# Wide-head attention in one block, transposed softmax sums, and the ternary feed-forward layer in one block

## The chip, the cores and the metric

The kernel runs on one core of a Trainium2 chip. The metric is the device time of one execution in microseconds (us); runs shown are medians of three. Five engines run their own instruction streams and meet at semaphores: TensorE (PE, with its weight loads shown apart as PEld), VectorE (DVE), ScalarE (ACT), GpSimd (POOL) and SyncE (SP), which here only issues DMAs.

## The reference

A decoder of four levels runs over x of shape (4, 512, 256). Each level is three sublayers, each of the form x = x + f(layernorm(x)). Cut to the ones that the change touches:

```python
# L0_attn: rotated q and k, one head of width 256, causal
q, k = rope(q), rope(k)
y = softmax(where(causal, (q @ k.T) / sqrt(256), -inf)) @ v
# L1_xattn: one head of width 256 over the context, output read transposed
x = softmax((xn @ Wq + bq) @ (ctx @ Wk + bk).T / sqrt(256)) @ (ctx @ Wv + bv)
y = swapaxes(x, 1, 2).reshape(b, s, d) @ Wo + bo
# L1_ffn: ternary weights
h = gelu(x @ ternary(W_fc).T)                      # (512, 1024)
y = layernorm(h, ln_w, ln_b) @ ternary(W_proj).T
# L3_xattn: masked keys
k = relu(ctx @ W.T + b) * D
y = softmax(where(key_mask, -1e30, relu(xn @ W.T + b) @ k.T)) @ ctx
# L0_xattn, L1_attn, L3_attn: 16 heads of width 16
y = concat_heads(softmax(q @ k.T * scale) @ v) @ Wo
```

## The kernel before

The four batches are done one after the other, in two loops: an early one of nine sublayers (L0, L1 and L2, the last of them only with the routing part of L2_ffn), run four times, then the expert layer for all batches, then a late one (L3), run four times. A batch is 512 rows, held as NT = 4 tiles of 128 rows (`x`) and, normalised and transposed, as columns (`xc`, or `xc_parts` where it is split into a high and a low part). Inside one iteration the sublayers follow each other strictly: each is one or several **blocks**. A block (`net.block()`, L113 to L124) gives every engine a list of instructions; all engines have to finish it before the next begins. Within a block the order on an engine is the order in which the code is written, and semaphores order the engines among each other.

Where a sublayer's last additions to x are made, VectorE works out the statistics of the next sublayer's norm tile by tile (`behind_tile`), POOL takes the root (`roots`), VectorE normalises, PE turns the tile (`turn_rest`, with two unneeded products before each tile that keep it busy) and ScalarE copies it out (`copy_turned`).

- `wide_attention` serves the one-head sublayers. Its caller runs `products` before it in a block of its own (the products of q, k and v, finished by ACT or DVE), L0_attn and L3_xattn a second small block besides (L0_attn: rotation of q and k on DVE and a scaling of q on ACT; L3_xattn: the mask's DMA, k times D, and two DVE operations on the mask). L1_xattn runs `add_output` behind it in a third block. In the attention block PE makes four score products (L475), DVE the maxima (L513 or L524; with a key mask also the multiplication by `keep`, L518), ACT the exponentials, then per tile PE turns the probabilities (L484), DVE copies them (L531), PE multiplies by v (L493) and DVE finishes (L1039, L1375 or L2315).
- `softmax_heads` serves the three sublayers with 16 heads, 12 times in all (3 sublayers, 4 batches). Behind the last pairs of heads it works off four groups: `totals` (L727) brings the softmax sums of a group onto rows by 4 products with 4 columns, DVE inverts them (L836) and spreads them (L838), `spread_inverse` (L734) turns the inverses back by 4 products with the identity, DVE scales (L842), PE projects (L741).
- `L1_ffn` runs in five blocks: a cast of the weights (L1434, L1439); eight up products in `products` with GELU on ACT (L208, L160); statistics of h and its normalisation (L1468 to L1474, POOL's root at L1462); the transposes (L1483) with high and low parts (L1490, L1497, L1500, L1506); `add_output` (L978, L990), which goes tile by tile through 16 products each.
- `ternary` quantises the weights of L1_ffn once, at the start of the program.

A float32 product shows as two instructions in the trace (L208, L475, L493, L734, L741), a transpose (L331, L484, L683, L1483) and an fp32r product as one.

Of the kernel before, what the change touches and what calls it, by code (L numbers as in the profile page):

```python
# [54 lines left out]
    "L1_ffn": [("fc", 2048), ("proj", 2048), ("ln_w", 8), ("ln_b", 8)],  # L55
# [387 lines left out]
def wide_attention(net, q, k, values, width, causal, finish, keep=None, gone=None, norm=None):  # L443

    masked = causal or keep is not None
    score_banks = (0, 1, 6, 7)
    with ExitStack() as ctx:
        probs = net.sbuf("probs", [P, NT, T], ctx=ctx)
        scores = net.sbuf("scores", [P, NT, T], ctx=ctx) if masked else None
        kept = net.sbuf("kept", [P, 2, T], ctx=ctx) if keep is not None else None  # L450
        probs_t = net.sbuf("probs_t", [P, 2, T], ctx=ctx)
        nmax = net.sbuf("nmax", [P, NT], ctx=ctx)
        total = net.sbuf("total", [P, NT], ctx=ctx)
        inverse = net.sbuf("inverse", [P, NT], ctx=ctx)
        span = [(t + 1) * P if causal else T for t in range(NT)]
        with net.block() as (block, sem):
            scores_done, kept_done, max_done, probs_done = sem("scores"), sem("kept"), sem("maximum"), sem("exp")
            turned_done, copied_done, out_done = sem("transposed"), sem("transpose copied"), sem("p @ v")
            inverse_done, tile_done = sem("1/sum"), sem("tile written")
            if norm is not None:  # L460
                open_norm(norm, sem, score_banks)

                @block.sync
                def _(sp):
                    wait_weights(norm, sp)

                @block.gpsimd
                def _(pool):
                    roots(norm, pool)

            @block.tensor
            def _(pe):
                def score(t):
                    for i, (a, b) in enumerate(zip(q, k)):
                        mm = pe.matmul(net.psum[:, score_banks[t], 0:span[t]], a[:, t * P:(t + 1) * P], b[:, 0:span[t]],  # L475
                                       start=i == 0, stop=i == len(q) - 1)
                    mm.then_inc(scores_done, 1)

                def turn(t):
                    pe.wait_ge(probs_done, t + 1)  # L480
                    if t >= 2:
                        pe.wait_ge(copied_done, t - 1)
                    for c in range(span[t] // P):
                        mm = pe.transpose(net.psum[:, 2 + t % 2, c * P:(c + 1) * P], probs[:, t, c * P:(c + 1) * P], net.ident)  # L484
                    mm.then_inc(turned_done, 1)

                def weigh(t):
# [4 lines left out]
                    for c in range(n):  # L492
                        mm = pe.matmul(net.psum[:, 4 + t % 2, 0:width], probs_t[:, t % 2, c * P:(c + 1) * P],  # L493
                                       values(c), start=c == 0, stop=c == n - 1)
                    mm.then_inc(out_done, 1)

                for t in range(NT):
# [6 lines left out]
                if norm is not None:  # L504
                    turn_rest(norm, pe, 0)

            @block.vector
            def _(dve):
                def maximum(t):
                    dve.wait_ge(scores_done, t + 1)  # L510
                    src = net.psum[:, score_banks[t], 0:span[t]]
# [3 lines left out]
                    if keep is not None:  # L515
                        if t >= 2:
                            dve.wait_ge(max_done, t - 1)
                        dve.tensor_tensor(kept[:, t % 2, :], src, keep, ALU.mult).then_inc(kept_done, 1)  # L518
                        dve.wait_ge(kept_done, t + 1)
                        src, mask = kept[:, t % 2, :], gone  # L520
                    else:
                        mask = net.causal[:, BANK - span[t]:BANK]

                    dve.tensor_tensor_reduce(scores[:, t, 0:span[t]], src, mask, -1.0, 3e38, ALU.add, ALU.min,  # L524
                                             nmax[:, t:t + 1]).then_inc(max_done, 1)

                def copy(t):
# [3 lines left out]
                    dve.tensor_copy(probs_t[:, t % 2, 0:span[t]], net.psum[:, 2 + t % 2, 0:span[t]])\  # L531
                       .then_inc(copied_done, 1)

                for t in range(NT):
# [2302 lines left out]
```

## Time and profile before

| | |
|---|---|
| median of 3 runs | 3905.13 us (3898.87 to 3908.40) |
| profiled execution | 3904.32 us, its span 3902.7 us |
| PE busy | 3237.0 us of the span (83%) |
| DVE busy | 1934.9 us (50%) |
| ACT busy | 1235.7 us (32%) |
| POOL busy | 405.2 us (10%) |
| mean granted TensorE clock | 0.918 |

The span is what the profile's rows cover; the time is 1.6 us more. Granted clock 1.00 is 2.4 GHz, 0.50 is 1.2 GHz. Engines overlap within a block, so the shares don't add up to the time; what counts is what each stage waits for last.

### The profile page before, as it was taken

The page shows a single profiled execution, that of the slowest core. Times are in us where ns is not written, and L with a number is a line of the kernel's source. Part 1 is how long each engine was busy: PE and PEld are TensorE (multiplying, and loading weights), DVE is VectorE, ACT ScalarE, POOL GpSimd, SP SyncE. Part 2 cuts the span into 40 slices and gives each one's busy share as a digit, 9 for nine tenths or more (in the row PEclk, how much of TensorE's full clock was granted, in tenths as well). Part 3 has the DMA queues.
Part 4 walks back from the last instruction along what each step waited for, and adds up shares of the span by engine and source line. Part 5 has one row for each costly group of instructions (what it writes and reads, how often), then busy time and mean ns, then how long its engine had stood idle before and what let it go on. Part 6 is the DMA issues. An engine that isn't in the chain of part 4 may idle for free. (4 is left out here: it accounts for less than half of the span.)

```text
span 3902.7 us, 48749 instructions
## 1 busy us (share of the span) xinstructions
PE 3237.0 (83%) x18369; PEld 2105.7 (54%) x18369; DVE 1934.9 (50%) x4653; ACT 1235.7 (32%) x2331; POOL 405.2 (10%) x405
## 2 busy tenths in 40 slices
PE   4898799779879878987978897897695889888888
PEld 2475555446554545656444565654693455555555
DVE  3664555466455556635546654563113434343343
ACT  1523235242224433321534242152232214232132
POOL 1010101110010101001110101101102010010100
PEclk9999899889989988999989898997897898998899
DMA  4000100200010010011011001102772110202011
GB/s 174 20 15 23 69 12 1 94 14 14 23 70 11 30 65 14 14 41 51 12 43 53 14 15 41 62 1 84 269 298 99 56 45 1 92 9 89 12 47 51
DMA packets 53209, 209.27 MB, mean 54 GB/s; under 512 B 4976, under 2 KB 37616, under 8 KB 41328
## 3 DMA queue, kind: packets, MB, share of 16 engines
q1 hardware_dynamic: 48128, 198.85, 13.5%
q0 software_dynamic: 1536, 4.20, 0.3%
q8 instruction: 158, 2.59, 0.3%
q10 hardware_dynamic: 3312, 3.02, 0.2%
q14 instruction: 75, 0.61, 0.0%
HBM read 186.89 MB, written 19.16 MB: 53 GB/s over the span
## 5 line engine op out<-in xcount | busy, mean ns | idle before, releaser
L799 DVE TENSOR_REDUCE nmax<-psum 128x1 f32<-128x512 f32 (+3 forms) x768 | 391.6, 551 | 162.0 <-PE psum L673 129.3
L324 POOL TENSOR_TENSOR rstd<-rstd,consts 128x1 f32<-128x1 f32 x160 | 94.4, 597 | 2017.9 <-DVE rstd L285 2017.9
L891 ACT ACTIVATE probs_odd<-psum 128x1024 f32<-128x1024 f32 x192 | 155.6, 810 | 260.7 <-PE psum L701 185.2
L108 PE MATMUL psum<-select 128*128 128x512 f32 x520 | 189.2, 479 | 51.1 <-PEq L120 51.1
L668 PE MATMUL psum<-ks,qs 64*128 64x512 f32 (+3 forms) x768 | 173.9, 447 | 62.6 <-DVE nmax L799 60.9
L1838 ACT ACTIVATE exps<-exps,nmax 128x512 f32<-128x512 f32 x256 | 183.3, 717 | 71.5 <-DVE nmax L1784 71.0
L346 ACT ACTIVATE xc<-psum 128x256 f32<-128x256 f32 x144 | 55.3, 384 | 459.0 <-PE psum L331 458.9
L1784 DVE CUSTOM_DVE_ANT_0 exps<-psum,mrows 128x512 f32<-128x512 f32 x256 | 166.1, 689 | 67.8 <-PE psum L1731 64.7
L891 ACT ACTIVATE probs_even<-psum 128x1024 f32<-128x1024 f32 x192 | 153.6, 811 | 107.6 <-PE psum L701 72.2
L668 PEld LDWEIGHTS psum<-ks,qs 64*128 64x128 f32 x768 | 75.1, 188 | 202.5 <-DVE nmax L799 122.2
L696 PE MATMUL psum<-qs,ks 64*128 64x512 f32 (+3 forms) x768 | 162.6, 415 | 6.8 <-ACT ks L857 5.9
L715 PE MATMUL psum<-probs_odd,v 128*32 128x512 f32 (+3 forms) x768 | 166.3, 512 | 0.0
L715 PE MATMUL psum<-probs_even,v 128*32 128x512 f32 (+3 forms) x768 | 166.3, 512 | 0.0
L108 PEld LDWEIGHTS psum<-select 128*128 128x128 f32 x520 | 104.2, 222 | 71.9 <-issue 56.9
L1742 PE MATMUL psum<-consts,exps 128*128 128x128 f32 x1024 | 138.9, 279 | 4.0 <-DVE arena L1792 1.5
L1742 PEld LDWEIGHTS psum<-consts,exps 128*128 128x128 f32 x1024 | 109.4, 141 | 56.1 <-ACT exps L1838 39.8
L741 PE MATMUL psum<-arena,o 128*128 128x256 f32 x384 | 130.5, 499 | 9.4 <-DVE o L842 9.4
L1753 PE MATMUL psum<-arena,v 128*64 128x512 f32 x512 | 134.8, 608 | 3.6 <-ACT arena L1851 3.2
L475 PE MATMUL psum<-k,q 128*128 128x512 f32 (+3 forms) x192 | 90.7, 635 | 53.7 <-PEq L120 53.7
L1144 PE MATMUL psum<-qkv_high,xc_parts 128*128 128x512 f32 x384 | 129.9, 414 | 0.0
L2364 PE MATMUL psum<-arena,hidden 128*128 128x256 f32 x512 | 119.6, 379 | 0.0
L2352 PE MATMUL psum<-xc,arena 128*128 128x512 f32 x256 | 114.6, 595 | 0.0
(405 smaller groups left out, 6776.9 us busy)
## 6 DMA issues: line engine op xcount, KB each, us to landing
arena<-in_w SPq DMA_DIRECT2D x23, 1028.0 KB, 5.0
arena<-in_w SPq DMA_DIRECT2D x23, 1024.0 KB, 5.4
arena<-in_pack_L_ffn SPq DMA_DIRECT2D x4, 5184.5 KB, 15.0
arena<-in_pack_L_xattn SPq DMA_DIRECT2D x4, 4744.0 KB, 15.2
arena<-in_pack_L_ffn SPq DMA_DIRECT2D x4, 4120.0 KB, 12.7
arena<-in_pack_L_attn SPq DMA_DIRECT2D x5, 2432.0 KB, 8.8
arena<-in_pack_L_attn SPq DMA_DIRECT2D x9, 1280.0 KB, 5.5
arena<-ternary SPq DMA_DIRECT2D x4, 2056.0 KB, 7.8
```

Of the source, the lines that this page charges most:

```text
L108: pe.matmul(self.psum[:, bank, :], self.select[:, 0, :], self.select[:, 0:BANK // P, :], start=True, stop=True)
L668: mm = pe.matmul(net.psum[:, bank_of(s + j), 0:w], qs[half, p, qt * P:(qt + 1) * P], ks[half, p, 0:w], start=True, stop=not causal)
L696: mm = pe.matmul(net.psum[:, 3 + 2 * (n % 2) + j, lo:T], ks[half, p, kt * P:(kt + 1) * P], qs[half, p, lo:T], start=True, stop=not causal)
L715: mm = pe.matmul(net.psum[u * PITCH:(u + 1) * PITCH, 7, lo:T], v[:, kt, 4 * g + u, :], probs((2 * g + u // 2) * steps + kt)[:, u % 2, lo:T ...
L741: mm = pe.matmul(net.psum[:, 1 + t // 2, t % 2 * D:(t % 2 + 1) * D], o[:, g, t * P:(t + 1) * P], W["wo"][:, g * D:(g + 1) * D], start=g == ...
L799: dve.tensor_reduce(nmax[:, p, qt, n % 2:n % 2 + 1], net.psum[:, bank_of(s), 0:w], AX.X, ALU.max, negate=True).then_inc(row_read, 1)
L891: act.activation(probs(n)[:, :, lo:T], net.psum[:, first:first + 2, lo:T], ACT.Exp, scale=scale).then_inc(probs_done, 1)
L1144: mm = pe.matmul(net.psum[:, 2 * slot(n) + h, :], parts[src][:, c, t * P:(t + 1) * P], w[:, j, at:at + BANK], start=c == 0 and i == 0, sto ...
L1742: mm = pe.transpose(net.psum[:, 4 + j, kt * P:(kt + 1) * P], e[:, m % ring, kt * P:(kt + 1) * P], net.ident)
L1753: mm = pe.matmul(net.psum[half, 6, :], v[:, kt, 2 * p + j, :], turned[p % 2][:, kt, j, :], start=kt == 0, stop=kt == NT - 1, tile_position ...
L1784: dve.tensor_tensor_reduce(e[:, m % ring, :], net.psum[:, 2 * (u % 2) + j, :], mrows[:, u % NT, :], -DK ** -0.5, 1e20, ALU.add, ALU.min, n ...
L1838: act.activation(e[:, m % ring, :], e[:, m % ring, :], ACT.Exp, bias=nmax[:, m % ring:m % ring + 1], scale=-1.0, accum_out=total[:, p % 2, ...
```

## The change

1. `wide_attention` takes the products, the rotation or weighing of k (and q), the attention and, for L1_xattn, the output product into one block. For L0_attn q is rotated on POOL (`settle.q`), k on DVE (`settle.k`); the scaling of q moves into the maximum's instruction. For L1_xattn the output product is made chunk by chunk (`project`), chunk 0 ahead of the last `weigh`.
2. In L3_xattn the mask's DMA is the first that SP issues, POOL makes `gone` from it, and the multiplication by `keep` is dropped.
3. In `softmax_heads` the 4-column products of `totals` and the products of `spread_inverse` become transposes, four of each per group.
4. `L1_ffn` is one block. The mean is taken off each tile as soon as its statistics are there; the root multiplies the output instead; the first four chunks are turned tile by tile. ACT writes the high part straight from PSUM and DVE the low part. The output goes chunk by chunk. The norm's offsets `ln_b` are projected once, in `ternary`, and added to x by POOL as a bias `bo`.

```diff
-def wide_attention(net, q, k, values, width, causal, finish, keep=None, gone=None, norm=None):
+def wide_attention(net, table, start, q, k, values, width, causal, finish, scale, settle=None, mask=None, output=None, norm=None):
...
+            @block.sync
+            def _(sp):
+                if mask is not None:
+                    sp.dma_start(mask.raw, mask.source).then_inc(loaded, 16)
+                fetch(start, sp)
+                wait_weights(norm, sp)
+            @block.gpsimd
+            def _(pool):
+                if mask is not None:
+                    pool.wait_ge(loaded, 16)
+                    pool.tensor_scalar(mask.gone, mask.raw.bitcast(U8), 0, MASKED, ALU.is_gt, ALU.mult).then_inc(mask_ready, 1)
+                if settle is not None and settle.q is not None:
+                    pool.wait_ge(dve_done, owner[0:len(q)].count("dve"))
+                    settle.q(pool, other_settled)
+                add_bias(start, pool, bias_done)
+                roots(norm, pool)
...
+                def project(c):
+                    src, w = output
+                    pe.wait_ge(tile_done, NT - 1 + c)
+                    for t in range(NT):
+                        mm = pe.matmul(net.psum[:, t, 0:D], src[:, c, t * P:(t + 1) * P], w[:, c * D:(c + 1) * D],
+                                       start=c == 0, stop=c == NC - 1)
...
                 for t in range(NT):
                     if t + 1 < NT:
                         turn(t + 1)
+                    if t == NT - 1 and output:
+                        project(0)
                     weigh(t)
+                if output:
+                    project(1)
...
-                    if keep is not None:
-                        dve.tensor_tensor(kept[:, t % 2, :], src, keep, ALU.mult).then_inc(kept_done, 1)
...
+                finish_products(0, scored)
+                if settle is not None:
+                    dve.wait_ge(dve_done, owner[0:scored].count("dve"))
+                    settle.k(dve, settled)
...
-                        mm = pe.matmul(net.psum[:, 0, 4 * t:4 * t + 4], o[:, g, t * P:(t + 1) * P], net.gather[:, 0:PITCH:8],
-                                       start=True, stop=True)
+                        mm = pe.transpose(net.psum[:, 0, t * P:(t + 1) * P], o[:, g, t * P:(t + 1) * P], net.ident)
...
-                        mm = pe.matmul(net.psum[:, 0, t * P:(t + 1) * P], wide_inverse[:, t, :, :].rearrange("p h d -> p (h d)"),
-                                       net.ident, start=True, stop=True)
+                        mm = pe.transpose(net.psum[:, 0, t * P:(t + 1) * P], wide_inverse[:, t, :, :].rearrange("p h d -> p (h d)"), net.ident)
```

L1_ffn's new block, PE and DVE:

```diff
+                def project(c):
+                    pe.wait_ge(low_done, max(c + 1, 2))
+                    ...
+                for n in range(2 * NT):
+                    up(n)
+                    if n in (5, 7):
+                        turn_early(n // 2 - 2)
+                turn_early(NT - 2)
+                turn_early(NT - 1)
+                for c in range(early, chunks):
+                    for t in range(NT):
+                        mm = turn(t, c)
+                    mm.then_inc(turned_done, 1)
+                for c in range(chunks):
+                    project(c)
+                turn_rest(norm, pe, 0)
...
+                for t in range(NT):
+                    for half in range(2):
+                        dve.bn_stats(stats[:, t, half, :], h[:, t, half * BANK:(half + 1) * BANK]).then_inc(stats_done, 1)
+                    dve.bn_aggr(mv[:, t, :], stats[:, t, :, :].rearrange("p a b -> p (a b)")).then_inc(mv_done, 1)
+                    dve.tensor_scalar(h[:, t, :], h[:, t, :], mv[:, t, 0:1], None, ALU.subtract).then_inc(centred, 1)
+                    dve.tensor_scalar(rstd[:, t:t + 1], mv[:, t, 1:2], LN_EPS, None, ALU.add).then_inc(guarded, 1)
+                for c in range(chunks):
+                    dve.scalar_tensor_tensor(out=low[:, c, :], in0=turned(c), scalar=W["ln_w"][:, c:c + 1], in1=high[:, c, :].bitcast(F32),
+                                             op0=ALU.mult, op1=ALU.subtract).then_inc(low_done, 1)
```

In the rows of the instruction order below, `x8` counts products as written (a float32 product is one here). PE before, in L1_xattn from the scores to the output product (k, q scores; consts,probs transposes; v,probs_t is `weigh`; arena_4,o is the output product):

```order
L475 MATMUL psum<-k,q 128x512 x8
L484 MATMUL psum<-consts,probs 128x128 x8
L493 MATMUL psum<-v,probs_t 128x256 x4
L484 MATMUL psum<-consts,probs 128x128 x4
L493 MATMUL psum<-v,probs_t 128x256 x4
L484 MATMUL psum<-consts,probs 128x128 x4
L493 MATMUL psum<-v,probs_t 128x256 x8
L120 UNCONDITIONAL_BRANCH
L974 UNCONDITIONAL_BRANCH
L978 MATMUL psum<-arena_4,o 128x256 x8
```

PE now, the same stretch:

```order
L514 MATMUL psum<-k,q 128x512 x8
L526 MATMUL psum<-consts,probs 128x128 x8
L535 MATMUL psum<-v,probs_t 128x256 x4
L526 MATMUL psum<-consts,probs 128x128 x4
L535 MATMUL psum<-v,probs_t 128x256 x4
L526 MATMUL psum<-consts,probs 128x128 x4
L535 MATMUL psum<-v,probs_t 128x256 x4
L543 MATMUL psum<-arena_4,o 128x256 x4
L535 MATMUL psum<-v,probs_t 128x256 x4
L543 MATMUL psum<-arena_4,o 128x256 x4
```

Half of the output product has moved ahead of the last tile's `weigh`, and the change of block (the two branches) is gone.

PE before, in L1_ffn (fc,xc_parts are the up products, consts,h the transposes; the first two of 64 rows of the output product stand):

```order
L208 MATMUL psum<-fc,xc_parts 128x512 x32
L120 UNCONDITIONAL_BRANCH
L1479 UNCONDITIONAL_BRANCH
L1483 MATMUL psum<-consts,h 128x128 x32
L120 UNCONDITIONAL_BRANCH
L974 UNCONDITIONAL_BRANCH
L978 MATMUL psum<-proj,hc_high 128x256
L978 MATMUL psum<-proj,hc_low 128x256
```

PE now:

```order
L1537 MATMUL psum<-fc,xc_parts 128x512 x24
L1541 MATMUL psum<-consts,h 128x128 x4
L1537 MATMUL psum<-fc,xc_parts 128x512 x8
L1541 MATMUL psum<-consts,h 128x128 x28
L1556 MATMUL psum<-proj,hidden_high 128x256
L1556 MATMUL psum<-proj,hidden_low 128x256
```

Four transposes of the first tile stand between the up products, and no change of block is left.

SP before, in L3_xattn (in_pack_L_ffn is the next sublayer's weight pack, in_key_mask the mask):

```order
L360 DMA arena_5<-in_pack_L_ffn 128x10369
L120 UNCONDITIONAL_BRANCH
L2302 UNCONDITIONAL_BRANCH
L2304 ISA
L2304 DMA raw<-in_key_mask 128x128
```

SP now:

```order
L480 UNCONDITIONAL_BRANCH
L483 ISA
L483 DMA raw<-in_key_mask 128x128
L360 DMA arena_5<-in_pack_L_ffn 128x10369
L120 UNCONDITIONAL_BRANCH
```

The mask's DMA stands ahead of the weight pack's, in the sublayer's only block.

## Rows read from the trace of the kernel before

**Rows 1.** The page: busy time of each engine.

```profile
PE 3237.0 (83%) x18369; PEld 2105.7 (54%) x18369; DVE 1934.9 (50%) x4653; ACT 1235.7 (32%) x2331; POOL 405.2 (10%) x405
```

**Rows 2.** Windows, L1_ffn and L3_xattn of one batch: busy (x), PEclk, DMA share, GB/s.

```profile
407.60:455.90 48.30, 27.71 (x144) 24.31 (x144) 24.05 (x50) 15.38 (x23) 8.99 (x10) 0.79 0.11 39
3329.70:3370.20 40.50, 29.14 (x96) 16.86 (x96) 17.00 (x46) 6.17 (x14) 2.36 (x4) 0.87 0.33 133
```

**Rows 3.** Timeline, L0_attn: start, duration, instruction, [idle before <- releaser].

```profile
63.77 3.62 PE L208 MATMUL psum<-arena,xc 128*128 128x256 f32 x16
64.58 0.68 DVE L169 TENSOR_TENSOR tmp<-psum,arena 128x512 f32<-128x512 f32 x1
...
70.95 6.25 PE L475 MATMUL psum<-k,q 128*128 128x128 f32 x16 [3.55 <-PEq L120]
...
77.23 0.69 DVE L524 CUSTOM_DVE_ANT_0 scores<-psum,consts 128x512 f32<-128x512 f32 x1 [1.15 <-PE psum L475]
```

**Rows 4.** Window in L0_attn's scores, and three in L1_ffn.

```profile
72.00:73.00 1.00, 1.00 (x4) 0.80 (x3) 0.00 (x0) 0.49 (x2) 0.00 (x0) 0.50 0.03 8
433.00:435.00 2.00, 2.00 (x18) 1.91 (x16) 1.97 (x4) 1.92 (x4) 0.57 (x2) 0.91 0.00 0
442.00:444.00 2.00, 2.00 (x11) 2.00 (x11) 0.00 (x0) 0.00 (x0) 0.00 (x0) 0.50 0.00 0
447.00:450.00 3.00, 3.00 (x27) 3.00 (x27) 0.94 (x4) 0.00 (x0) 0.54 (x1) 1.00 0.00 0
```

**Rows 5.** Timeline, end of L1_xattn.

```profile
396.60 0.48 DVE L1375 TENSOR_SCALAR o<-psum,inverse 128x256 f32<-128x256 f32 x1 [1.01 <-PE psum L493]
...
399.13 3.69 PE L978 MATMUL psum<-arena,o 128*128 128x256 f32 x16 [0.92 <-PEq L120]
400.27 0.42 DVE L990 TENSOR_TENSOR x<-x,psum 128x256 f32<-128x256 f32 x1 [1.46 <-PE psum L978]
```

**Rows 6.** Timeline, L1_ffn.

```profile
407.61 1.06 ACT L1434 ACTIVATE fc<-arena 128x1024 fp32r<-128x1024 f32 x1 [0.74 <-PEq L120]
...
409.91 8.90 PE L208 MATMUL psum<-fc,xc_parts 128*128 128x512 f32 x32 [3.45 <-PEq L120]
...
419.75 4.85 DVE L1468 BATCH_NORM_STATS2 stats<-h 128x6 f32<-128x512 f32 x8 [10.82 <-PEq L120]
...
426.39 2.98 DVE L1474 TENSOR_SCALAR h<-h,mean_var,rstd 128x1024 f32<-128x1024 f32 x4 [1.48 <-POOL rstd L1462]
...
429.68 5.48 PE L1483 MATMUL psum<-consts,h 128*128 128x128 f32 x32 [10.87 <-PEq L120]
```

**Rows 7.** Timeline, end of L1_attn: first addition to x, next sublayer's first DMA issue.

```profile
363.45 0.42 DVE L847 TENSOR_TENSOR x<-x,psum 128x256 f32<-128x256 f32 x1 [2.17 <-PE psum L741]
...
370.29 0.33 SPq L360 DMA_DIRECT2D arena<-ternary  x1
```

**Rows 8.** Timeline, L3_xattn: scores of batch 0, then batch 1.

```profile
3113.24 8.59 PE L475 MATMUL psum<-k,q 128*128 128x512 f32 x16 [9.13 <-PEq L120]
...
3337.96 0.88 DVE L2309 TENSOR_SCALAR k<-k,arena 128x512 f32<-128x512 f32 x2 [0.32 <-PEq L120]
...
3344.89 0.43 DVE L2311 TENSOR_SCALAR keep<-raw 128x512 f32<-128x512 uint8 x1 [6.04 <-DMA raw<-in_key_mask]
...
3345.95 9.99 PE L475 MATMUL psum<-k,q 128*128 128x512 f32 x16 [9.10 <-PEq L120]
3349.74 0.69 DVE L518 TENSOR_TENSOR kept<-psum,keep 128x512 f32<-128x512 f32 x1 [4.09 <-PE psum L475]
```

**Rows 9.** Groups by line: shapes, count, busy us, mean ns, idle before them.

```profile
L741 PE MATMUL psum<-arena,o 128*128 128x256 f32 x384 | 130.5, 499 | 9.4 <-DVE o L842 9.4
L734 PE MATMUL psum<-consts,wide_inverse 128*128 128x128 f32 x384 | 66.5, 326 | 14.0 <-DVE wide_inverse L838 14.0
L683 PE MATMUL psum<-consts,spread 128*128 128x128 f32 x384 | 62.0, 284 | 0.9
L727 PE MATMUL psum<-consts,o 128*128 128x4 f32 x384 | 56.5, 270 | 17.9 <-ACT o L867 9.0 <-DVE qs L815 4.7 <-DVE o L842 4.1
```

More of the change, by code:

```diff
@@ L438, in _, with x_of, __init__ @@
                     act.activation(of_tile(xc, t), turned_tile(t), ACT.Copy)
-def wide_attention(net, q, k, values, width, causal, finish, keep=None, gone=None, norm=None):
-    masked = causal or keep is not None
-    score_banks = (0, 1, 6, 7)
+def x_of(norm, t):
+    return norm.x[:, t, :]
+class Settle:
+    def __init__(self, k, q, steps):
+        self.k, self.q, self.steps = k, q, steps
+class KeyMask:
+    def __init__(self, raw, gone, source):
+        self.raw, self.gone, self.source = raw, gone, source
+def wide_attention(net, table, start, q, k, values, width, causal, finish, scale, settle=None, mask=None, output=None, norm=None):
+    masked = causal or mask is not None
+    owner = [p.engine for p in table]
+    scored = len(q) + len(k)
+    span = [(t + 1) * P if causal else T for t in range(NT)]
     with ExitStack() as ctx:
@@ L449, in wide_attention @@
         scores = net.sbuf("scores", [P, NT, T], ctx=ctx) if masked else None
-        kept = net.sbuf("kept", [P, 2, T], ctx=ctx) if keep is not None else None
         probs_t = net.sbuf("probs_t", [P, 2, T], ctx=ctx)
[L452 to L455, printed above, removed]
+        nmax, total, inverse = (net.sbuf(name, [P, NT], ctx=ctx) for name in ("nmax", "total", "inverse"))
@@ L459, in wide_attention @@
             inverse_done, tile_done = sem("1/sum"), sem("tile written")
[L460 to L469, printed above, removed]
+            bias_done, product_out, added = sem("bias added to x"), sem("output of a tile"), sem("output of a tile added to x")
+            loaded = sem("mask loaded")
@@ new lines, in wide_attention @@
+            open_norm(norm, sem, (4, 5, 6, 7) if output else (0, 1, 2, 3))
+            @block.sync
[14 more added lines that the diff above has]
+                roots(norm, pool)
@@ L1442, in L1_ffn @@
-        hh, hl = (net.sbuf(f"hc_{part}", [P, F // P, T], F32R, ctx=ctx) for part in ("high", "low"))
-        table = []
-        for t in range(NT):
-            for half in range(2):
-                terms = [(part[:, k, t * P:(t + 1) * P], fc[:, k * F + half * BANK:k * F + (half + 1) * BANK])
-                         for k in range(NC) for part in parts]
-                table.append(Product("act", P, BANK, summed(terms), h[:, t, half * BANK:(half + 1) * BANK],
-                                     ("act", ACT.Gelu, None, 1.0)))
@@ L2292, in L3_xattn @@
         q, k = sb("q", [P, NC, T]), sb("k", [P, NC, T])
-        raw, keep, gone = sb("raw", [P, T // 4], I32), sb("keep", [P, T]), sb("gone", [P, T])
+        raw, gone = sb("raw", [P, T // 4], I32), sb("gone", [P, T])
         table = []
```

270 lines of the change are left out of this document (158 added, 112 removed), and 1 row of the table WIDTHS.

## The prediction, made before the changed kernel ran

> **What bounds the kernel now.** I read the page first: PE is busy for 83% of the span, no other engine for more than half [rows 1]. That is an average over stages, so I read the timeline of one batch, sublayer by sublayer, and the windows of the ones that change. In L1_ffn PE is busy for 27.7 of 48.3 us at a mean granted clock of 0.79, in L3_xattn for 29.1 of 40.5 us at 0.87 [rows 2]: these are stages of waits, with PE's slow stretches a consequence of them. The waits are of three kinds. First, changes of block: PE stands 3.55 us while q and k are rotated [rows 3], 0.92 us ahead of L1_xattn's output product [rows 5], 3.45 and 10.87 us in L1_ffn [rows 6]. Second, DVE waits 6.04 us for a mask whose DMA was issued behind a weight pack, and PE stands 9.1 us [rows 8]. Third, after a long idle the clock is 0.50: the window at 72 us shows it behind L0_attn's idle [rows 4]. In the tails of the 12 calls of `softmax_heads` PE is the bound itself: over 48 groups it idled 17.9 us ahead of L727 and 14.0 us ahead of L734, against 56.5 and 66.5 us of work [rows 9].
>
> **L0_attn, one block.** PE ends the products at 63.77 + 3.62 = 67.4 us. DVE ends its finishing at 65.3, and k's rotation is two more operations of 0.68 us: 66.7. q's rotation on POOL may start two products earlier, about 61.7 (a 128x256 instruction takes 3.62 / 16 = 0.226 us, a product of four 128x512 ones 1.8 us) [rows 3]. No row shows a rotation on POOL. L1_ffn has ten POOL instructions in 8.99 us [rows 2], 0.9 us each, or 2.2 us if four did all the work: q is ready between 63.5 and 66.1, before PE wants it either way. So the scores start at 67.45, not 70.95: 3.5 us. Before, the last maximum began 6.28 us after the first score. At full clock the 16 instructions with 5120 columns take 4.5 us, and 0.2 us for the hand-over: 1.6 us more. Together 5.0 us in each batch, **-20**. If the clock stayed low, -14.
>
> **L1_xattn, one block.** The change of block between products and scores goes (0.8 us by the nearest one [rows 5]). But the output product's first half now stands ahead of the last tile's `weigh`. Before, `weigh` of tile 3 ran from 396.4 to 398.2 (it ended 0.92 us before 399.13, eight instructions of 0.226 us), while DVE finished tile 2 until 397.08. Now PE waits until 397.1, projects until 398.9, weighs until 400.7; DVE finishes tile 3 until 401.4; two more instructions, and the first addition to x starts at 402.1 instead of 400.27 [rows 5]. What follows is bound by DVE both times. Queued behind the wait are `weigh` of tile 3 and all that ends the sublayer. 1.8 - 0.75 = 1.1 us lost per batch, **+4**; bounds -3 (nothing lost but the change of block gained) and +7.
>
> **L1_ffn, one block.** PE waits only for the two casts of fc, the later of which ends at 408.67: it starts 1.2 us earlier. The statistics no longer wait for all GELUs; DVE's own chain becomes the bound: per tile two statistics of 0.61 us, one operation over 1024 elements of 0.745 us, and 0.4 us (my estimate) for aggregate, guard and hand-overs: 2.4 us [rows 6]. With the second half tile ready at about 412, tile 0 is centred at 413.9 and tile 3 at 421.1. Twenty transposes are left then, at 5.48 / 32 = 0.171 us: 424.5. The 64 output products follow; high and low parts come every 0.7 us per chunk (one DVE operation), PE needs 0.96 us or more, so PE is the bound. At full clock an fp32r instruction takes about 0.12 us, at half 0.21 us [rows 4]. I let 2 us pass at half: 8.6 us, to 433.1. All four tiles come out together, so what is left is DVE's chain of additions and norm, which in L1_attn's end, with the same grouping, took 6.84 us from the first addition to the next sublayer [rows 7]: 440.2, against 455.9. 16 us in each batch, **-64**. All output products at half clock would cost 4.8 us a batch (-45); up products at full clock would give 2 more (-72). POOL's new cast and bias addition lie beside the up products; if they took as long as all its work in the stage does now, 9 us [rows 2], they would end at 417, when nothing waits for them.
>
> **L3_xattn.** The mask's DMA comes ahead of the weight pack, and the weighing of k follows its product: that ended at 3337.64 (0.32 us before 3337.96), so with 0.88 us for the weighing and a hand-over the scores start at 3338.65 instead of 3345.95, 7.3 us earlier. They took 8.59 us in one batch and 9.99 in the next; at full clock 16 x 0.45 = 7.2 us. Is it full? PE's idle shrinks from 9.1 to 2 us. An idle of 0.92 us was followed by 16 instructions in 3.69 us, full speed [rows 5]; idles of 3.45 and 3.55 us by the half clock. 2 us is nearer the first; I take full, and keep 1.4 and 2.8 us a batch for the range. Dropping the multiplication by `keep`, 0.69 us [rows 8], brings the copies behind the last maximum 0.6 us forward. 7.3 + 1.4 + 0.6 and 7.3 + 2.8 + 0.6, two batches each: **-40**; with the half clock -32.
>
> **Transposed sums.** Each group costs PE 56.5 / 48 + 66.5 / 48 = 2.56 us. Four transposes cost 62.0 / 96 = 0.65 us (L683) [rows 9], at half clock 0.68 (above): 1.3 us a group. DVE's operations keep their sizes. As PE is the bound there, 48 x 1.27 = **-61**. If only the last group of each call counted, where it goes from 2.56 to 1.3 us with nothing beside it, it would be -15; if the projections at half clock (L741: 0.34 us of busy time per instruction against 0.226 at full clock) became fast too, 44 us more. I keep -40 to -80 for the range.
>
> The rule that speaks against this: row 433 to 435 shows 18 transposes, nothing else on PE, and the clock going from 0.50 to 0.91 in that window [rows 4], so transposes raised it. The Trainium skill (TensorE: Matmul & The Clock Gate, Part 4: PE-mode transpose) states that transposes don't count as activity for the clock in the way that products do. By the rule the tails would stay at 1.2 GHz, by the row they keep what they had; the trace disagrees with the rule, which is why it is a rival below with a small chance.
>
> **Ternary, once.** A copy of 1024 elements (0.75 us), 8 products, 16 instructions of 0.226 us (3.6 us), a copy out of 0.4 us and hand-overs of 0.7 us, all in one chain before the weights are stored: **+5**; at half clock +9.
>
> **Sum:** -20 + 4 - 64 - 40 - 61 + 5 = -176. Against the profiled execution's 3904.3 us this is 3728.3; its time is 0.8 us under the median of the runs, so 3729.
>
> **Rivals.**
> - *The freed time in the tails was covered* (chance 0.10). For it: ACT's exponentials alternate with PE there. Against it: the small idle of PE [rows 9]. Sums give 20 instead of 61: 3770.
> - *L1_ffn only loses its changes of block* (0.07), because DVE's chain, new waits of PE and a low clock take the rest: four changes of about 1 us in four batches, 16 instead of 64: 3777. For it: DVE has 24 us of work in the stage [rows 2]. Against it: PE stands 10.87 us between up products and transposes, most of it behind DVE work that could have begun with the first GELU [rows 6].
> - *Transposes don't hold the clock* (0.06). Projections of the tails all at half: 384 x 0.45 = 173 us against 130.5, +42 [rows 9]; L1_ffn's output at half, +19: 3790.
> - *Slower than before* (0.02): PE's denser work lowers the granted clock everywhere. PE's 3237 us of busy time at a mean of 0.918 would have to grow by more than 176 us, so it decides once the mean falls below 0.918 x 3237 / 3413 = 0.87; at 0.85 it is +259, 3988. Against it: dense windows show 1.00 [rows 4].
>
> **How the numbers follow.** The forecast as worked out has 0.75. Its own terms between their bounds give 3695 to 3760. The range reaches to the first two rivals, 3695 to 3777; outside of it I leave the third, the slower case, and a tail under 3695. No change that a measurement could tell (within 0.3%, 12 us) would need several terms gone at once: 0.01. Faster 0.97, slower 0.02.
>
> **What the changed profile would show.** L0_attn: scores start within 0.2 us behind the products, full clock. L1_xattn: PE idle 0.7 us ahead of the first half of the output product, the stage longer by 1 us. L1_ffn: about 32 us; centred tiles every 2.4 us; output products in 8 to 9 us. L3_xattn: no wait for the mask, about 30 us. `softmax_heads`: 0.6 to 0.7 us for each four transposes, the calls about 5 us shorter. Mean clock at or above 0.93. The prediction is wrong if the calls' tails keep their length, if k's weighing or q's rotation comes after the products, or if the windows of L1_ffn's output show 0.50 throughout.

## The result, and the profile after

| | median us (runs) | profiled run | span | mean clock |
|---|---|---|---|---|
| before | 3904.63 (4) | 3904.3 | 3902.7 | 0.918 |
| after | 3708.69 (4; 3706.65 to 3722.05) | 3708.26 | 3706.6 | 0.937 |

The ratio is 0.9507, 95% interval 0.9481 to 0.9532: 196 us less, where 176 were forecast. The page's line of busy times against [rows 1]:

```profile
PE 3134.1 (85%) x18001; PEld 2011.6 (54%) x18001; DVE 1907.2 (51%) x4623; ACT 1225.3 (33%) x2323; POOL 422.8 (11%) x417
```

PE lost 103 us of work and 368 instructions, the span 196 us. The length of a stage (one sublayer) can be read from SyncE's timeline: each sublayer begins with SyncE's first issue in it, which is that of the next one's weight pack, and in L3_xattn of the changed kernel that of the mask. Sums over the four batches, in us:

| stage | before | after | difference | forecast |
|---|---|---|---|---|
| start, with the ternary weights | 50.2 | 56.9 | +6.7 | +5 |
| L0_attn | 153.4 | 132.1 | -21.3 | -20 |
| L1_xattn | 149.2 | 152.9 | +3.7 | +4 |
| L1_ffn | 193.5 | 126.2 | -67.3 | -64 |
| L3_xattn | 159.5 | 120.1 | -39.4 | -40 |
| L0_xattn, L1_attn, L3_attn (transposed sums) | 1284.8 | 1202.7 | -82.1 | -61 |
| all others | | | +3.6 | 0 |

Five terms came within 3.3 us each of their forecast; the transposed sums gave 21.1 us more.

**L0_attn** (timeline, against [rows 3]; the stage begins 6.75 us later, for the start grew, and its last products 6.3 us later): q is rotated on POOL, k on VectorE, and the scores follow the products.

```profile
68.23 1.27 POOL L1095 TENSOR_TENSOR q<-tmp 128x512 f32<-128x512 f32 x1 [8.13 <-DVE tmp L169]
69.45 1.28 POOL L1096 TENSOR_TENSOR q<-tmp 128x512 f32<-128x512 f32 x1
70.09 3.62 PE L502 MATMUL psum<-arena,xc 128*128 128x256 f32 x16
72.22 0.68 DVE L1096 TENSOR_TENSOR k<-tmp 128x512 f32<-128x512 f32 x1
73.55 4.48 PE L514 MATMUL psum<-k,q 128*128 128x128 f32 x16
```

POOL ends at 70.73, VectorE at 72.90, the products at 73.71: both rotations are covered by the products. The idle of 3.55 us is gone, and the scores take 4.48 us instead of 6.25.

**L1_xattn** (timeline, against [rows 5]): PE waits for tile 2 ahead of the first half of the output product, and `weigh` of the last tile (L535, second row of PE) comes behind it.

```profile
385.77 0.48 DVE L1436 TENSOR_SCALAR o<-psum,inverse 128x256 f32<-128x256 f32 x1 [1.01 <-PE psum L535]
386.31 1.99 PE L543 MATMUL psum<-arena,o 128*128 128x256 f32 x8 [0.65 <-DVE o L1436]
388.14 1.89 PE L535 MATMUL psum<-v,probs_t 128*128 128x256 f32 x8
...
390.68 1.99 PE L543 MATMUL psum<-arena,o 128*128 128x256 f32 x8 [0.65 <-DVE o L1436]
391.48 0.42 DVE L615 TENSOR_TENSOR x<-x,psum 128x256 f32<-128x256 f32 x1 [0.86 <-PE psum L543]
```

**L1_ffn** (timeline and windows, against [rows 2] and [rows 6]; the stage begins at 398.7 instead of 407.6):

```profile
401.72 0.69 DVE L1595 BATCH_NORM_STATS2 stats<-h 128x6 f32<-128x512 f32 x1 [0.85 <-ACT h L1582]
403.56 0.75 DVE L1599 TENSOR_SCALAR h<-h,mean_var 128x1024 f32<-128x1024 f32 x1
405.39 0.60 PE L1541 MATMUL psum<-consts,h 128*128 128x128 f32 x4
405.85 0.75 DVE L1599 TENSOR_SCALAR h<-h,mean_var 128x1024 f32<-128x1024 f32 x1
...
410.42 0.75 DVE L1599 TENSOR_SCALAR h<-h,mean_var 128x1024 f32<-128x1024 f32 x1
411.23 3.96 PE L1541 MATMUL psum<-consts,h 128*128 128x128 f32 x20 [1.63 <-DVE h L1599]
422.61 0.48 DVE L1609 SCALAR_TENSOR_TENSOR x<-psum,rstd,x 128x256 f32<-128x256 f32 x1 [4.93 <-PE psum L1556]
```

```profile
398.70:430.40 31.70, 25.26 (x144) 21.89 (x145) 21.89 (x50) 13.41 (x22) 8.75 (x10) 0.89 0.16 59
414.00:416.00 2.00, 2.00 (x14) 2.00 (x13) 2.00 (x4) 2.00 (x5) 0.00 (x0) 0.68 0.00 0
416.00:418.00 2.00, 2.00 (x20) 2.00 (x19) 1.68 (x3) 0.33 (x1) 0.00 (x0) 1.00 0.00 0
```

A tile is centred (its mean taken off, L1599) every 2.29 us, and PE, which stood 3.45 and 10.87 us here, now stands 2.27, 0.66 and 1.63 us. The output products run from 414.85 to about 422.9, 8.1 us (7.9 to 8.4 us in the four batches), the first ones at a clock of 0.68 over two microseconds, then at 1.00.

**L3_xattn** (timeline, against [rows 8]): the mask is on its way at 2971.24 and POOL has it at 2975.69. No maximum waits for it.

```profile
2971.24 0.35 SPq L483 DMA_DIRECT2D raw<-in_key_mask  x1
2971.65 0.42 SPq L360 DMA_DIRECT2D arena<-in_pack_L_ffn  x1
2975.69 1.95 POOL L491 TENSOR_SCALAR gone<-raw 128x512 f32<-128x512 uint8 x1 [6.38 <-DMA raw<-in_key_mask]
2980.10 7.11 PE L514 MATMUL psum<-k,q 128*128 128x512 f32 x16 [1.85 <-DVE k L2405]
2982.09 0.69 DVE L574 CUSTOM_DVE_ANT_0 scores<-psum,gone 128x512 f32<-128x512 f32 x1 [2.14 <-PE psum L514]
```

PE stands 1.85 us instead of 9.1, and the scores take 7.11 us, full speed, in all four batches. One batch of the four is 1.9 us longer than the others (31.5 against 29.5 us), for its first eight instructions took 5.60 us instead of 3.67.

**The tails of `softmax_heads`** (groups by line, against [rows 9]): the output projections L812 (L741 before), the spreading L806, the totals L800.

```profile
L812 PE MATMUL psum<-arena,o 128*128 128x256 f32 x384 | 101.7, 411 | 9.4 <-DVE o L913 9.4
L806 PE MATMUL psum<-consts,wide_inverse 128*128 128x128 f32 x192 | 31.6, 287 | 14.3 <-DVE wide_inverse L909 14.3
L800 PE MATMUL psum<-consts,o 128*128 128x128 f32 x192 | 30.8, 283 | 19.4 <-ACT o L938 9.0 <-DVE o L913 5.7 <-DVE qs L886 4.7
```

The sums' own work fell from 123.0 to 62.4 us, the 61 us of the forecast. But the projections, which the change doesn't touch, fell too, from 130.5 to 101.7 us. The windows show why: a stretch of L3_attn's tail before (first fence), and the like stretch after. In a row stand the window, its length, the busy time of PE, PEld, DVE, ACT and POOL, and then the granted clock.

```profile
3060.36:3061.36 1.00, 0.89 (x8) 0.92 (x8) 0.00 (x0) 1.00 (x2) 0.00 (x0) 1.00 0.00 0
3061.36:3062.36 1.00, 0.79 (x9) 0.46 (x8) 0.69 (x2) 0.31 (x2) 0.00 (x0) 0.63 0.06 16
3061.00:3067.00 6.00, 5.56 (x34) 4.77 (x33) 1.37 (x3) 1.42 (x3) 0.00 (x0) 0.55 0.01 3
3067.00:3070.00 3.00, 3.00 (x8) 2.46 (x9) 0.69 (x2) 0.00 (x0) 0.00 (x0) 0.50 0.00 0
```

```profile
2943.05:2944.05 1.00, 0.88 (x10) 0.70 (x10) 0.22 (x1) 1.00 (x2) 0.00 (x0) 1.00 0.00 0
2944.05:2945.05 1.00, 0.63 (x10) 0.43 (x6) 0.47 (x2) 0.69 (x2) 0.00 (x0) 1.00 0.00 0
2943.00:2949.00 6.00, 4.97 (x39) 3.57 (x39) 2.08 (x6) 2.12 (x4) 0.00 (x0) 1.00 0.00 0
```

Both come from a full clock. Before, it fell to half (1.2 GHz) right behind a group of 128x4 products, in two microseconds in which PE was busy for 0.89 and 0.79 us, stayed there, and eight projection instructions took 3.76 us; after, in the like two microseconds, PE was busy for 0.88 and 0.63 us, less than before, the clock stayed at full, and the eight take 1.89 us (timelines of before, then after). These rows show what stood ahead of the fall; that it was the cause is a matter for experiments 3 and 4.

```profile
3060.47 1.02 PE L727 MATMUL psum<-consts,o 128*128 128x4 f32 x8 [0.37 <-DVE qs L815]
...
3065.26 1.84 PE L727 MATMUL psum<-consts,o 128*128 128x4 f32 x8 [0.23 <-DVE o L842]
3066.96 3.76 PE L741 MATMUL psum<-arena,o 128*128 128x256 f32 x8
```

```profile
2946.14 0.63 PE L800 MATMUL psum<-consts,o 128*128 128x128 f32 x4 [0.49 <-DVE o L913]
2946.60 1.89 PE L812 MATMUL psum<-arena,o 128*128 128x256 f32 x8
```

### The profile page after: what moved, and what is told of

Same layout as the page of the kernel before. It is cut to its first block and busy times, and to the rows that moved or that the text cites. A ratio compares the mean times of both kernels' runs of the same rounds, so it can differ in the third digit from the quotient of the medians.

```text
span 3706.6 us, 47547 instructions
## 1 busy us (share of the span) xinstructions
PE 3134.1 (85%) x18001; PEld 2011.6 (54%) x18001; DVE 1907.2 (51%) x4623; ACT 1225.3 (33%) x2323; POOL 422.8 (11%) x417
## 5 line engine op out<-in xcount | busy, mean ns | idle before, releaser
L870 DVE TENSOR_REDUCE nmax<-psum 128x1 f32<-128x512 f32 (+3 forms) x768 | 391.7, 552 | 160.5 <-PE psum L746 130.5
L741 PE MATMUL psum<-ks,qs 64*128 64x512 f32 (+3 forms) x768 | 173.5, 446 | 62.4 <-DVE nmax L870 60.8
L741 PEld LDWEIGHTS psum<-ks,qs 64*128 64x128 f32 x768 | 74.8, 187 | 204.7 <-DVE nmax L870 115.0
L108 PEld LDWEIGHTS psum<-select 128*128 128x128 f32 x520 | 106.2, 227 | 70.7 <-issue 56.5
L1845 PEld LDWEIGHTS psum<-consts,exps 128*128 128x128 f32 x1024 | 109.4, 141 | 56.1 <-ACT exps L1941 39.8
L1928 POOL TENSOR_TENSOR arena<-consts,inverse 128x1024 f32<-128x1024 f32 x32 | 60.8, 1899 | 495.8 <-PE psum L1865 289.0
L1895 DVE COPY arena<-psum 128x512 f32<-128x512 f32 x128 | 88.0, 688 | 46.2 <-PE psum L1856 39.7
## 6 DMA issues: line engine op xcount, KB each, us to landing
arena<-in_pack_L_ffn SPq DMA_DIRECT2D x4, 5184.5 KB, 16.8
```

The source lines that it names most:

```text
L108: pe.matmul(self.psum[:, bank, :], self.select[:, 0, :], self.select[:, 0:BANK // P, :], start=True, stop=True)
L741: mm = pe.matmul(net.psum[:, bank_of(s + j), 0:w], qs[half, p, qt * P:(qt + 1) * P], ks[half, p, 0:w], start=True, stop=not causal)
L870: dve.tensor_reduce(nmax[:, p, qt, n % 2:n % 2 + 1], net.psum[:, bank_of(s), 0:w], AX.X, ALU.max, negate=True).then_inc(row_read, 1)
L1845: mm = pe.transpose(net.psum[:, 4 + j, kt * P:(kt + 1) * P], e[:, m % ring, kt * P:(kt + 1) * P], net.ident)
```

## The experiments

Times are medians; every ratio is to the kernel before, run on the same chip, and the bracket is its 95% interval. "After" below is the kernel with 3708.7 us. The kernel before itself had 3904.6, 3906.7, 3906.4 and 3911.3 us in the four sets of runs, so a difference of a few us between medians of different sets says nothing.

**1. The sums alone, and everything but the sums.** The first kernel is the one before with this edit in `totals` and `spread_inverse`, and with VectorE's reciprocal reading its 16 sums where the transposes leave them; the second is the one after with all that reversed.

```diff
-mm = pe.matmul(net.psum[:, 0, 4 * t:4 * t + 4], o[:, g, t * P:(t + 1) * P], net.gather[:, 0:PITCH:8], start=True, stop=True)
+mm = pe.transpose(net.psum[:, 0, t * P:(t + 1) * P], o[:, g, t * P:(t + 1) * P], net.ident)
...
-mm = pe.matmul(net.psum[:, 0, t * P:(t + 1) * P], wide_inverse[:, t, :, :].rearrange("p h d -> p (h d)"), net.ident, start=True, stop=True)
+mm = pe.transpose(net.psum[:, 0, t * P:(t + 1) * P], wide_inverse[:, t, :, :].rearrange("p h d -> p (h d)"), net.ident)
```

> The kernel before with one part of the change: the softmax sums and their inverses turned by transposes (both products, and the reciprocal's strided read). Theory work (the gain is the shorter PE work, 48 groups x 1.27 us): 3904.6 - 61 = 3844. Theory work and clock (the tails also run at 2.4 GHz for longer, as the stages of the changed kernel show, 82 us over the 12 calls): 3904.6 - 82 = 3823. Rival, covered by ACT: 3885.

Measured: 3821.5 us, 0.9786 [0.9766, 0.9806], clock 0.926: -85 us.

> The changed kernel with the sums by 4-column products and the inverses by products with the identity again. Theory work: 3708.7 + 61 = 3770. Theory work and clock: 3708.7 + 82 = 3791; then L3_attn goes back from about 110 to 119 to 122 us a batch, L0_xattn and L1_attn by 5 us each, and the windows of L3_attn's tail show two stretches at 0.50 again.

Measured: 3795.6 us, 0.9703 [0.9671, 0.9736], clock 0.926: 87 us over after. Both expectations gave two sums, by the work alone (3844 and 3770) and by work and clock (3823 and 3791); the second fits. The sums are worth 85 to 87 us and the rest of the change 111 to 113; they add up. The sums are the mis-sized term.

**2. Each transpose issued twice.** As many instructions of PE in the sums as before, all of them transposes.

```diff
-for t in range(NT):
+for t in 2 * list(range(NT)):
```

> The changed kernel, each of the four transposes of sums and inverses issued twice (eight instead of four, same result). PE's time per group is then about 1.05 us twice, as with the products of before, but all of it is transposes. If the clock stays up because 128-column transposes stand where 4-column products stood, the doubled kernel loses only the work, 48 x 2 x 0.5 = 48 us: 3757, and is 30 us or more under the one with the sums undone. If the clock came from the shorter tails only, it equals the one with the sums undone, 3791. If transposes did not count for the clock at all, it would be the slowest of all, above 3791.

Measured: 3751.7 us, 0.9612 [0.9582, 0.9643], clock 0.940. That is 43 us over after and 44 under the kernel with both sums undone: about half of the 87 us is fewer instructions. The other half goes with a higher clock; whether that is due to the transposes or to the width of the products, this run can't tell (experiment 4 does).

**3. Which of the two sums.** One of the two edits of experiment 1 reversed in the kernel after, the other kept.

> The kernel after, with the row totals of the softmax_heads groups taken by 4-column products again; the spreading of the inverses stays transposed. Undoing both cost 87 us. By their work alone the totals have 1.18 - 0.65 = 0.53 us a group, 25 us of it, and the spreading 1.39 - 0.65 = 0.74 us, 35 us. Theory A (the rest, 26 us, is the clock, which falls in front of the narrow 4-column products at the start of each tail): this kernel is 51 us over the kernel after, about 3760, with a mean granted clock near 0.928. Theory B (the clock follows the total of PE's waits and both edits share it by their work): 87 x 25/60 = 36 us, about 3745, with half of the loss in clock.

Measured: 3767.9 us, 0.9654 [0.9622, 0.9686], clock 0.926: +59 us.

> The kernel after, with the inverses spread by products with the identity again; the totals stay transposed. Theory A (the clock belongs to the totals): 35 us of work and nothing more, about 3744, clock as in the kernel after, 0.937. Theory B (both share it): 87 x 35/60 = 51 us, about 3760, clock near 0.931. Theory C (neither is enough alone to lose the clock): each of the two undone edits costs only its work, and the 26 us show only where both are undone.

Measured: 3727.9 us, 0.9545 [0.9517, 0.9574], clock 0.939: +19 us. Theory A holds for the place of the clock (it goes down with the totals, not with the spreading), but its two sums missed: 3760 and 3744 were expected. The groups of both kernels, first that with totals as products, then that with spreading as products:

```profile
L813 PE MATMUL psum<-arena,o 128*128 128x256 f32 x384 | 135.6, 514 | 9.4 <-DVE o L914 9.4
L800 PE MATMUL psum<-consts,o 128*128 128x4 f32 x384 | 57.9, 274 | 17.8 <-ACT o L939 9.0 <-DVE qs L887 4.7 <-DVE o L914 4.1
```

```profile
L813 PE MATMUL psum<-arena,o 128*128 128x256 f32 x384 | 98.5, 402 | 9.4 <-DVE o L914 9.4
L806 PE MATMUL psum<-consts,wide_inverse 128*128 128x128 f32 x384 | 56.1, 289 | 14.2 <-DVE wide_inverse L910 14.2
```

With 4-column totals the projections take 135.6 us, with transposed ones 98.5. And the spreading's 384 products, 66.5 us in [rows 9], take 56.1 us once the clock holds: a part of what I had booked as work was clock, so undoing them costs 56.1 - 31.6 = 24.5 us of work and not 35. Measured were 19 us. The two halves come to 59 + 19 = 78 us against 87 together; the 9 us between them are not explained.

**4. Totals as wide products.** Is it the transpose that keeps the clock? In the kernel with both sums undone, the totals' products get the identity and 128 columns (and the reciprocal reads its sums as in the kernel after; its 48 calls take 12.4 us either way).

```diff
-mm = pe.matmul(net.psum[:, 0, 4 * t:4 * t + 4], o[:, g, t * P:(t + 1) * P], net.gather[:, 0:PITCH:8], start=True, stop=True)
+mm = pe.matmul(net.psum[:, 0, t * P:(t + 1) * P], o[:, g, t * P:(t + 1) * P], net.ident, start=True, stop=True)
```

> The kernel with both sums undone (3795.6 us, clock 0.926), but each product of the row totals taken with the identity and 128 columns instead of 4; the instructions of PE are the same in number, none is a transpose. Theory A (the 4 columns lose the clock in the tails): the output projections of softmax_heads come down from 124.6 us to about 100, the clock to about 0.94, and the time is near the one of the kernel that issues each transpose twice, 3750. Theory B (it is the form, or the smaller number of instructions, that kept the clock): the projections stay at 125 us or more, the clock at 0.926, the time 3795 to 3810.

Measured: 3761.8 us, 0.9616 [0.9594, 0.9637], clock 0.936. More columns and the same number of instructions are 34 us faster, and the two intervals, this one and [0.9671, 0.9736], lie apart:

```profile
L814 PE MATMUL psum<-arena,o 128*128 128x256 f32 x384 | 107.2, 429 | 9.4 <-DVE o L915 9.4
L800 PE MATMUL psum<-consts,o 128*128 128x128 f32 x384 | 54.9, 286 | 19.4 <-ACT o L940 9.0 <-DVE o L915 5.7 <-DVE qs L888 4.8
```

Theory A: in these tails no transpose is needed, 128 columns instead of 4 are enough. The six kernels side by side (busy us of the three groups):

| totals / spreading | totals | spreading | projections | clock | us |
|---|---|---|---|---|---|
| products of 4 columns / products | 56.5 | 67.1 | 124.6 | 0.926 | 3795.6 |
| products of 4 columns / transposes | 57.9 | 38.0 | 135.6 | 0.926 | 3767.9 |
| products of 128 columns / products | 54.9 | 56.6 | 107.2 | 0.936 | 3761.8 |
| transposes twice / transposes twice | 51.8 | 52.5 | 93.3 | 0.940 | 3751.7 |
| transposes / products | 30.8 | 56.1 | 98.5 | 0.939 | 3727.9 |
| transposes / transposes (after) | 30.8 | 31.6 | 101.7 | 0.937 | 3708.7 |

One profiled execution is a rough measure of the projections. But over all kernels of this case the two kinds don't overlap: 124.6, 130.5 and 135.6 us in the three with 4-column totals, 93.3 to 109.2 us in the ten with 128 columns, transposed or not. The last 10 us between the 128-column products (3761.8) and the doubled transposes (3751.7) are within the intervals.

**5. L1_ffn: statistics behind the last GELU.** The one block stays; what goes is VectorE's early start.

```diff
+dve.wait_ge(gelu_done, 2 * NT)
 for t in range(NT):
...
-    if n in (5, 7):
-        turn_early(n // 2 - 2)
-turn_early(NT - 2)
-turn_early(NT - 1)
+for t in range(NT):
+    turn_early(t)
```

> The kernel after, where VectorE in L1_ffn begins the statistics of the hidden tiles only when the last GELU is done, and all transposes stand behind the up products; the sublayer keeps its one block. Theory A (most of the 16.8 us a batch came from statistics beside the up products): the last GELU ends about 408.0 instead of 408.5, the fourth tile is centred 4 x 2.3 us later, at 417.2 instead of 411.2, so the stage grows by 6 us, and by 1 to 2 more as PE stands some 3 us and comes back at half the clock: 38 to 40 us a batch, 24 to 32 in all, 3733 to 3741. Rival (the gain is the changes of block): the stage stays at 31.7 us within 1 us, 3709.

Measured: 3741.2 us, 0.9583 [0.9559, 0.9607]; L1_ffn 38.6, 38.7, 40.9 and 38.6 us. Of the 16.8 us a batch 7.7 came from the early statistics; the stage with the early start taken away is still 9 us under the one before. How these 9 us divide between the changes of block and the shorter chain of operations, no run here shows. In its timeline PE stands where it didn't:

```profile
411.21 0.75 DVE L1598 TENSOR_SCALAR h<-h,mean_var 128x1024 f32<-128x1024 f32 x1
412.01 0.66 PE L1541 MATMUL psum<-consts,h 128*128 128x128 f32 x4 [3.04 <-DVE h L1598]
414.30 1.11 PE L1541 MATMUL psum<-consts,h 128*128 128x128 f32 x4 [1.63 <-DVE h L1598]
```

Behind 3.04 us idle the first four transposes take 0.66 us, the next four 1.11: the clock is at half by then.

**6. L3_xattn: the mask's DMA behind the weight pack.**

```diff
-if mask is not None:
-    sp.dma_start(mask.raw, mask.source).then_inc(loaded, 16)
 fetch(start, sp)
+if mask is not None:
+    sp.dma_start(mask.raw, mask.source).then_inc(loaded, 16)
```

> The kernel after with the mask's DMA issued behind that of the weight pack in L3_xattn; block, products and additions as they are. Theory A (half or more of the 10 us a batch in this stage was the mask queued behind the pack, whose transfer lands some 15 us after its issue): the mask lands near 14.5 us into the stage instead of 4.4, the first maximum starts near 17 us instead of 10.9, and the stage takes 35 to 36 us instead of 29.1, +24 to +30 in all, 3733 to 3739. Rival (the packets of the two transfers alternate, so that the order of issue matters little, and the gain came from the one block): the mask lands within 1 to 5 us of its issue, it is ready before the scores, and the stage stays at 29.1, 3709.

Measured: 3735.2 us, 0.9558 [0.9537, 0.9579]; L3_xattn 34.7, 34.5, 35.3 and 35.3 us. Theory A: issued 0.54 us behind the pack instead of 0.41 us ahead of it, the 64 KB are there for POOL 15.0 us after their issue instead of 4.45.

```profile
2973.94 0.34 SPq L360 DMA_DIRECT2D arena<-in_pack_L_ffn  x1
2974.48 0.34 SPq L484 DMA_DIRECT2D raw<-in_key_mask  x1
2989.50 1.95 POOL L491 TENSOR_SCALAR gone<-raw 128x512 f32<-128x512 uint8 x1 [17.35 <-DMA raw<-in_key_mask]
2991.59 0.69 DVE L574 CUSTOM_DVE_ANT_0 scores<-psum,gone 128x512 f32<-128x512 f32 x1 [8.79 <-POOL gone L491]
```

The order of two issues is 5.0 of the stage's 9.9 us a batch, 20 us in all. The ratios to the kernel before (0.9558 and 0.9507) make it 20 us too; the 26.5 us between the two medians are from different sets of runs.

**7. L1_xattn: the first half of the output product behind the last `weigh`.**

```diff
-    if t == NT - 1 and output:
-        project(0)
     weigh(t)
 if output:
+    project(0)
     project(1)
```

> The changed kernel with both halves of L1_xattn's output product behind the last tile's weigh. Theory (the wait for tile 2 and the half product ahead of weigh delay the last tile): the first addition comes 1.4 us earlier a batch, L1_xattn falls from 38.2 to 36.8 us, 3703. Rival (the tail is bound by DVE anyway): 38.2 us, 3709.

Measured: 3710.5 us, 0.9498 [0.9475, 0.9522], where 3703 were expected. The stage did what was expected in each batch (36.38 us instead of 38.22, 0.93 under before), and the time doesn't show it: in this kernel's profile L1_ffn grew by 5.0 us and L3_attn by 7.0, code that wasn't touched. Low-clock stretches had moved; a time alone can't settle a gain of 7 us here, but the stage can.

**8. PE kept busy in waits.** Three edits: that of experiment 7, 32 products into a free bank in L0_ffn's wait for `simn`, 10 in the wait ahead of the ternary bias product.

```diff
 mm.then_inc(colsum_done, 1)
+net.keep_warm(pe, 32, bank=0)
 pe.wait_ge(sim_done, 1)
...
+net.keep_warm(pe, 10, bank=2, after=(step, 7))
 pe.wait_ge(step, 9)
```

> The kernel after with three edits, each read by its own stage. First, the output product's first half of the one-block sublayers stands behind the last weighing again: L1_xattn 36.4 us instead of 38.2 a batch, -7 in all. Second, 32 products into a free bank fill PE's wait of 8.03 us in L0_ffn, where the clock was 0.50 for some 13 us after it: if the wait costs the clock, the 16 instructions behind it take 1.8 to 2.1 us instead of 3.60 and L0_ffn falls from 81.7 to 76 to 78 us a batch, -15 to -22 in all; if DVE bounds what follows, L0_ffn loses the 1.8 us at most, -7. Third, 10 such products in the wait ahead of the ternary bias product: its 16 instructions take 3.6 us instead of 5.46 and the first stage starts at 55.1 instead of 56.9; if they add work only, it starts at 56.9 or later. Together about 3680 if all three work.

Measured: 3695.4 us, 0.9460 [0.9437, 0.9482], the lowest median here, though its interval still touches that of after. About 3680 were expected, so this missed. By stage: L1_xattn -7.4, as expected; L0_ffn -10.3 (81.8 to 79.2 us a batch), between the -15 of the one expectation and the -7 of the other; the start -1.0 instead of -1.8. L2_attn and L3_attn, whose code is as it was, grew by 7.5 and 9.8 us. In L0_ffn (this kernel, then after) the products into a free bank took 9.13 us and ended 0.8 us late, but what follows runs at full clock:

```profile
186.45 9.13 PE L108 MATMUL psum<-select 128*128 128x512 f32 x32
195.42 1.85 PE L1269 MATMUL psum<-simn,xc 128*128 128x16 f32 x16
```

```profile
193.26 3.60 PE L1269 MATMUL psum<-simn,xc 128*128 128x16 f32 x16 [8.03 <-DVE simn L1364]
```

Why 2.6 us a batch and not the 4 to 6 expected: the expectation put all 13 us of half clock behind the wait. In windows of one microsecond of after the clock is at half from about 186.8 to 200.1, and 6.5 us of that are the wait itself. The 6.8 us behind it cost 3.4 us at half speed, and the overrun of 0.8 us takes its part back.

Adding two and six such products in L1_ffn's waits for tiles 2 and 3:

> The kernel with warm products in waits (3695.4 us) plus 2 and 6 such products in PE's two waits for centred tiles in L1_ffn (0.66 and 1.63 us idle). If these waits cost the clock in the output products, whose first ones run at half (0.68 over two microseconds), L1_ffn falls from 31.8 to about 30.8 us a batch, -4 in all, 3691; if the low stretch has another cause, the stage stays within 0.2 us and the time within what a measurement can tell.

Measured: 3698.1 us, 0.9453 [0.9431, 0.9474], L1_ffn 32.6, 32.0, 31.8 and 31.9 us. No gain, but the run doesn't answer its question. In the kernel of experiment 8, to which the products were added, the output products already ran at full clock in all four batches (7.9 us each), though a wait of 1.63 us stood unfilled in each; its low stretch stood at the up products, where the first 24 instructions took 7.35 to 7.38 us in three batches against 5.74 in the other. So the two filled waits had nothing to give there. That other batch had up products at full clock and the waits of 0.66 and 1.63 us, as three batches of after have, and there the clock falls; why it held here stays open.

## Why the prediction was right, and where it was not

- **L0_attn** (-20, measured -21.3), **L1_xattn** (+4, +3.7), **L3_xattn** (-40, -39.4): the mechanisms are in the rows, q and k covered by the products, 0.65 us of wait and half a product ahead of the last `weigh`, a mask for which nobody waits. Experiment 7 confirms that of L1_xattn by undoing it; experiment 6 shows that the order of the two issues is half of L3_xattn's gain. For L0_attn no run undoes the change: there the rows alone speak.
- **L1_ffn** (-64, -67.3): the chain ran at 2.29 us a tile, not 2.4; the output products took 8.1 us, not 8.6; only the end was longer, 7.77 us from the first addition (422.61) to the next stage (430.38) instead of 6.84. (The sum as written ends at 439.9, not 440.2.) The rival, that only the changes of block go, falls to experiment 5.
- **Ternary** (+5, +6.7): the forecast took the 16 instructions at full clock. They took 5.46 us instead of 3.6, behind an idle of 8.98 us. This is the half-clock bound (+9) in part; in experiment 8, with ten products ahead of them, they took 4.26.

```profile
42.23 0.69 DVE L1483 COPY shift<-arena 128x1024 f32<-128x1024 f32 x1
43.07 5.46 PE L1461 MATMUL psum<-arena,shift 128*128 128x256 f32 x16 [8.98 <-DVE shift L1483]
```

- **Transposed sums** (-61, -82.1 by stage, -85 to -87 by undoing): the mis-sized term, and the step of the prediction that failed. The forecast took the sums' own work as the whole effect. It named the projections' low clock, 44 us if all of it went, and left it out of the range of the term; 29 us of it went in the profiled execution. The row was there to read: L741 at 0.34 us an instruction against 0.226. The question not asked was what PE did ahead of each low stretch. In the stretch shown above 128x4 products stood there, and experiments 3 and 4 show for the tails as a whole that they cost the clock.
- **Transposes don't hold the clock** (rival, 0.06): falls. With all transposes issued twice the clock was 0.940, with as many products 0.926 (4-column totals) or 0.936 (128 columns). The Trainium skill (TensorE: Matmul & The Clock Gate, Part 4: PE-mode transpose) states that transposes don't count as activity for the clock as products do; these three runs disagree with it, as [rows 4] did (0.91 there is the mean of the two microseconds in which the clock came from 0.50).
- **The tails' freed time was covered** falls with experiment 1; **slower by a lower clock** with the mean of 0.937.

The miss was towards faster, and the time lies inside the range. The range itself was narrower than its terms: with every term at its worst bound they add up to -115 us, 3790 and not the 3760 that the prediction names. No term came near that, so the slip did no harm here.

## What to carry to other kernels

Where a clock is low although PE is busy, look at the shape of the products just ahead of it, not only at idle time: here 4-column products, swapped for a 128-wide form that does the same sum, made the unrelated products behind them 29 us shorter. Where a small DMA is waited for, look at what was issued ahead of it on its queue. And judge an edit of a few us by its own stage in each batch: on this kernel other stages move by as much when low-clock stretches shift.

## What the runs showed of the hardware that was not expected

- The clock fell from 1.00 to 0.50 behind 4-column products, in two microseconds in which PE was busy for 1.68 of 2.00 us, and held at 1.00 at the same place of the code with 128-column transposes, with PE busy for 1.51 of 2.00 us.
- The same totals by products of 128 columns instead of 4 made the whole kernel faster: 3761.8 instead of 3795.6 us.
- A sum by transposes takes one instruction where the product takes two (x192 against x384 in the groups): 30.8 us against 54.9 us for the same totals, 0.16 us for a transpose against 0.14 us for each of the product's two.
- After 8.03 us of idle PE stayed at half clock for 6.8 us of work, the 3.60 us of the next group and the products behind it; products nobody reads, put in that wait, gave back 2.6 us a batch.
- The same waits of 0.66 and 1.63 us in L1_ffn, behind up products at full clock, had a fall of the clock behind them in three batches of the kernel after (0.50 over some 3 us) and none in one batch of the kernel of experiment 8, where only other stages differ.
